# Row stage of an attention layer: the projection as three products of rounded and remaining parts

## The edit

The projection matrix and the turned tokens are each kept as two tiles of type float32r: a rounded part and what remains (value minus rounded part). The projection of 128 tokens becomes three products added in PSUM: rounded tokens with rounded matrix, rounded tokens with remaining matrix, remaining tokens with rounded matrix; each streams 192 columns and has 128 tokens as weights. ScalarE writes the rounded tokens, VectorE subtracts them from PSUM to make the remaining ones, and the PSUM buffer is free after that subtraction. All copies of row products go to ScalarE. The set-up makes the two matrix parts on VectorE and the rows of ones and zeros on GpSimd.

```diff
-        tt = sb("tt", [C + 1, 2, TR_W * 128])
+        w1_hi = sb("w1_hi", [C + 1, CH], F32R)
+        w1_lo = sb("w1_lo", [C + 1, CH], F32R)
+        tt_hi = sb("tt_hi", [C + 1, 2, TR_W * 128], F32R)
+        tt_lo = sb("tt_lo", [C + 1, 2, TR_W * 128], F32R)
...
-            nc.gpsimd.memset(tt[C:C + 1, :, :], 1.0).then_inc(set_up, 1)
+            ones = h[C:C + 1, 0, 0:TR_W * 128]
+            nc.gpsimd.memset(ones, 1.0).then_inc(set_up, 1)
+            pool.wait_ge(set_up, 5)
+            for slot in range(2):
+                nc.gpsimd.tensor_copy(tt_hi[C:C + 1, slot, :], ones).then_inc(set_up, 1)
+                pool.wait_ge(set_up, 2 * slot + 6)
+                nc.gpsimd.tensor_tensor(tt_lo[C:C + 1, slot, :], ones, ones, ALU.subtract).then_inc(set_up, 1)
+                pool.wait_ge(set_up, 2 * slot + 7)
...
             def project(q, i):
-                pe.wait_ge(t_free, NS * q + i + 3)
+                pe.wait_ge(hi_ready, NS * q + i + 1)
                 pe.wait_ge(h_ready, NS * q + i + 1)
                 pe.sem_inc(begun, 1)
                 for j in range(TR_W):
-                    at = CH * (j % 2)
-                    last = nc.tensor.matmul(ph[:, i % 2, j // 2, at:at + CH], tt[:, i % 2, 128 * j:128 * (j + 1)],
-                                            w1[:, :], start=True, stop=True)
+                    tokens, at = slice(128 * j, 128 * (j + 1)), CH * (j % 2)
+                    out = ph[:, i % 2, j // 2, at:at + CH]
+                    nc.tensor.matmul(out, tt_hi[:, i % 2, tokens], w1_hi[:, :], start=(j % 2 == 0), stop=False)
+                    nc.tensor.matmul(out, tt_hi[:, i % 2, tokens], w1_lo[:, :], start=False, stop=False)
+
+                pe.wait_ge(t_free, NS * q + i + 3)
+
+                pe.sem_inc(begun, 1)
+                for j in range(TR_W):
+                    tokens, at = slice(128 * j, 128 * (j + 1)), CH * (j % 2)
+                    last = nc.tensor.matmul(ph[:, i % 2, j // 2, at:at + CH], tt_lo[:, i % 2, tokens], w1_hi[:, :],
+                                            start=False, stop=(j % 2 == 1))
                 last.then_inc(h_full, 1)
             def rows(q, i):
                 pe.wait_ge(h_ready, NS * q + i + 3)
-                if i % 2:
-                    pe.wait_ge(even_kept, UNITS * q + i // 2 + 1)
-                else:
-                    pe.wait_ge(odd_kept, UNITS * q + i // 2 + 1)
+                pe.wait_ge(f_free, NS * q + i + 1)
...
             def keep_tokens(q, i):
                 act.wait_ge(t_full, NS * q + i + 5)
-                nc.scalar.activation(tt[0:C, i % 2, :], pt[0:C, i % 2, :], ACT.Copy).then_inc(t_free, 1)
+                act.wait_ge(h_full, NS * q + i + 1)
+                act.sem_inc(begun, 1)
+                nc.scalar.activation(tt_hi[0:C, i % 2, :], pt[0:C, i % 2, :], ACT.Copy).then_inc(hi_ready, 1)
             def relu(q, i):
-                act.wait_ge(h_full, NS * q + i + 1)
+                act.wait_ge(h_full, NS * q + i + 3)
...
-                nc.scalar.activation(segment(i), pf[:, :, 0:HALF_W], ACT.Copy).then_inc(even_kept, 1)
+                nc.scalar.activation(segment(i), pf[:, :, 0:HALF_W], ACT.Copy).then_inc(f_free, 1)
             def step(q, i, more):
                 if i + 1 < NS or more:
                     keep_tokens(q, i + 1)
                 relu(q, i)
-                if i % 2:
+                if i:
                     keep_rows(q, i - 1)
...
-            def keep_rows(q, i):
-                dve.wait_ge(f_full, NS * q + i + 1)
-                nc.vector.tensor_copy(segment(i), pf[:, :, 0:HALF_W]).then_inc(odd_kept, 1)
+            def low_part(q, i):
+                dve.wait_ge(hi_ready, NS * q + i + 1)
+                dve.wait_ge(h_full, NS * q + i + 1)
+                dve.sem_inc(begun, 1)
+                nc.vector.tensor_tensor(tt_lo[0:C, i % 2, :], pt[0:C, i % 2, :], tt_hi[0:C, i % 2, :].bitcast(F32),
+                                        ALU.subtract).then_inc(t_free, 1)
             def step(q, i, more):
                 n, b = i // 2, i % 2
                 if n + 1 < UNITS or more:
                     normalise(q, n + 1, b)
+                if i + 1 < NS or more:
+                    low_part(q, i + 1)
                 if n + 3 < UNITS or more:
                     stats(q, n + 3, b)
-                if i and i % 2 == 0:
-                    keep_rows(q, i - 1)
```

More of the change, by code:

```diff
@@ L859, in attention_rows @@
         t_full, t_free = sem("t_full"), sem("t_free")
+        hi_ready = sem("hi_ready")
         h_full = sem("h_full")
@@ L862, in attention_rows @@
         f_full = sem("f_full")
-        even_kept, odd_kept = sem("even_kept"), sem("odd_kept")
+        f_free = sem("f_free")
         seg_stored = [sem(f"seg_stored{slot}") for slot in range(SEG_SLOTS)]
@@ L891, in store @@
             def store(q, g):
-                sp.wait_ge(even_kept, UNITS * q + g + 1)
-                sp.sem_inc(begun, 1)
-                sp.wait_ge(odd_kept, UNITS * q + g + 2)
+                sp.wait_ge(f_free, NS * q + 2 * g + 3)
                 sp.sem_inc(begun, 1)
@@ L932, in _ @@
             pool.wait_ge(set_up, 4)
-            nc.gpsimd.memset(tt[C:C + 1, :, :], 1.0).then_inc(set_up, 1)
+            ones = h[C:C + 1, 0, 0:TR_W * 128]
[6 more added lines that the diff above has]
+                pool.wait_ge(set_up, 2 * slot + 7)
             for slot in range(SEG_SLOTS):
                 pool.sem_inc(seg_stored[slot], 64)
-            pool.wait_ge(set_up, 5)
             def moments(q, n):
@@ L974, in _ @@
             pe.wait_ge(loaded, 16 * len(PRE))
-            pe.wait_ge(set_up, 5)
-            pe.wait_ge(fold, 3)
+            pe.wait_ge(set_up, 9)
+            pe.wait_ge(fold, 5)
             def transpose(q, i):
@@ L1038, in _ @@
         def _(act):
-            act.sem_inc(t_free, 2)
             act.sem_inc(h_ready, 2)
-            act.wait_ge(set_up, 5)
+            act.sem_inc(f_free, 1)
+            act.wait_ge(set_up, 9)
             def keep_tokens(q, i):
                 act.wait_ge(t_full, NS * q + i + 5)
-                nc.scalar.activation(tt[0:C, i % 2, :], pt[0:C, i % 2, :], ACT.Copy).then_inc(t_free, 1)
+                act.wait_ge(h_full, NS * q + i + 1)
+                act.sem_inc(begun, 1)
+                nc.scalar.activation(tt_hi[0:C, i % 2, :], pt[0:C, i % 2, :], ACT.Copy).then_inc(hi_ready, 1)
             def relu(q, i):
-                act.wait_ge(h_full, NS * q + i + 1)
+                act.wait_ge(h_full, NS * q + i + 3)
                 nc.scalar.activation(h[:, i % 2, :].rearrange("p (j n) -> p j n", j=2), ph[:, i % 2, :, 0:2 * CH],
@@ L1077, in _ @@
                 step(PAIRS // U - 1, i, False)
+            keep_rows(PAIRS // U - 1, NS - 1)
         @block.vector
         def _(dve):
-            dve.sem_inc(odd_kept, 1)
+            dve.sem_inc(t_free, 2)
+            dve.sem_inc(h_full, 2)
             def stats(q, n, b):
@@ L1141, in _ @@
                         .then_inc(fold, 1)
+                    dve.wait_ge(fold, 3)
+                    nc.vector.tensor_copy(w1_hi[:, :], w1[:, :]).then_inc(fold, 1)
+                    dve.wait_ge(fold, 4)
+                    nc.vector.tensor_tensor(w1_lo[:, :], w1[:, :], w1_hi[:, :].bitcast(F32), ALU.subtract).then_inc(fold, 1)
                 if n == 1:
@@ L1144, in _ @@
                         normalise(0, 0, b)
+            low_part(0, 0)
             step(0, 0, True)
@@ L1150, in _ @@
                 step(PAIRS // U - 1, i, False)
-            keep_rows(PAIRS // U - 1, NS - 1)
 def attention_columns(nc, w, fwd, back, matrices_loaded, inv2, rows_in, cols_out):
```

## What the kernel has to compute

```python
def _L1_attn_ref(x, w1, bn1_gamma, bn1_beta, bn1_mean, bn1_var, r, i, rb, ib, w2, ...):
    h = jnp.einsum('bnc,hc->bnh', x, w1)                 # 96 -> 192 channels
    h = jax.nn.relu(_bn(h, bn1_gamma, bn1_beta, bn1_mean, bn1_var))
    X = jnp.fft.fft(h, axis=1, norm='ortho')
...
t = t + _L1_attn_ref(_ln_t(t), ...)                      # _ln_t: layer norm over 96 channels
```

## The kernel as it stood

| what | value |
|---|---|
| median of 3 runs | 3418.55 us (3411.22 to 3424.55) |
| the profiled execution | 3428.48 us, span 3426.3 us |
| the row stage, 1985 to 2353 us of the span | 368.00 us |
| busy in it: PE, PEld | 350.95, 244.43 us |
| busy in it: DVE, ACT, POOL | 260.83, 222.24, 214.59 us |
| granted TensorE clock in it | 0.96 of full speed |

### Profiler output for the unedited kernel

How to read it: one execution, slowest core, us unless ns; L and a number is a source line. 1 busy time by engine, 2 the same in 40 slices (tenths; PEclk the granted TensorE clock), 3 DMA queues, 4 the chain that set the end, 5 groups by cost and what they waited for, 6 DMA issues and landing times. The chain is left out here.

```text
span 3426.3 us, 107665 instructions
## 1 busy us (share of the span) xinstructions
PE 3113.8 (91%) x39480; PEld 2487.9 (73%) x39480; DVE 2164.6 (63%) x6071; ACT 1984.4 (58%) x3233; POOL 1240.2 (36%) x1789
## 2 busy tenths in 40 slices
PE   6999999999999999999999789996999998677776
PEld 5888888888888888888888566664888888233333
DVE  3645646546556456455455376674767676799998
ACT  3555555555555555555455255564666666688887
POOL 4524424424334334244233165552000000355555
PEclk9999999999999999999999889998999999899999
DMA  2434544455265255344433586666756562967652
GB/s 85 69 60 92 82 79 94 62 92 103 46 113 87 56 94 87 69 91 72 81 65 61 99 280 200 194 173 152 175 136 154 135 156 74 235 159 167 146 126 63
DMA packets 369597, 390.75 MB, mean 114 GB/s; under 512 B 193607, under 2 KB 333995, under 8 KB 368811
## 3 DMA queue, kind: packets, MB, share of 16 engines
q1 hardware_dynamic: 369066, 383.77, 52.2%
HBM read 220.09 MB, written 163.58 MB: 112 GB/s over the span
## 5 line engine op out<-in xcount | busy, mean ns | idle before, releaser
L631 ACT ACTIVATE c_lin<-c_ph,c_coef 128x384 f32<-128x384 f32 x1152 | 719.1, 669 | 616.8 <-PE c_ph L486 613.3
L730 DVE TENSOR_TENSOR c_s<-c_lin,c_ph 128x384 f32<-128x384 f32 x1152 | 638.4, 554 | 521.4 <-ACT c_lin L631 515.5
L500 PE MATMUL c_pv<-c_w,c_s 128*64 128x96 f32 x13824 | 659.6, 250 | 0.0
L500 PEld LDWEIGHTS c_pv<-c_w,c_s 128*64 128x64 f32 x13824 | 587.4, 137 | 96.6 <-issue 96.6
L397 POOL CAST c_x_hi<-c_xn 96x384 fp32r<-96x384 f32 x384 | 192.6, 502 | 1119.6 <-ACT c_xn L623 1115.8
L481 PE MATMUL c_ph<-c_x_hi,c_w_hi 97*128 97x384 f32 x1152 | 430.0, 373 | 9.0 <-issue 7.5
L623 ACT ACTIVATE c_xn<-c_px,c_shift,c_rstd 96x384 f32<-96x384 f32 x384 | 254.2, 662 | 274.4 <-PE c_px L469 272.7
L399 POOL TENSOR_TENSOR c_x_lo<-c_xn,c_x_hi 96x384 fp32r<-96x384 f32 x384 | 385.6, 1004 | 30.8
L486 PE MATMUL c_ph<-c_x_lo,c_w_hi 97*128 97x384 f32 x1152 | 391.6, 340 | 0.7 <-issue 0.4
L482 PE MATMUL c_ph<-c_x_hi,c_w_lo 97*128 97x384 f32 x1152 | 389.0, 338 | 0.0
L481 PEld LDWEIGHTS c_ph<-c_x_hi,c_w_hi 97*128 97x128 f32 x1152 | 217.3, 189 | 145.3 <-issue 120.5
(11 more groups left out here) (143 smaller groups left out, 5407.2 us busy)
## 6 DMA issues: line engine op xcount, KB each, us to landing
rows<-r_seg SPq DMA_DIRECT2D x256, 192.0 KB, 2.9
zt<-c_u SPq DMA_DIRECT2D x384, 96.0 KB, 2.4
c_z<-zt SPq DMA_DIRECT2D x96, 384.0 KB, 6.7
m_a<-rows SPq DMA_DIRECT2D x96, 288.0 KB, 5.1
c_xl<-in_x SPq DMA_DIRECT2D x32, 768.0 KB, 5.3
c_res<-in_x SPq DMA_DIRECT2D x96, 256.0 KB, 4.2
t<-c_res SPq DMA_DIRECT2D x96, 256.0 KB, 3.1
r_t<-t SPq DMA_DIRECT2D x32, 768.0 KB, 5.2
```

What stands on the lines that cost most here:

```text
L500: last = nc.tensor.matmul(pv[SIDE * half:SIDE * (half + 1), i % 2, C * j:C * (j + 1)], s[:, i % 2, m, at:at + SIDE], w2[:, m, :], start=(m ...
L631: nc.scalar.activation(lin[:, m, :], ph[:, m, 0:BN], ACT.Identity, bias=coef[:, m, 1:2], scale=coef[:, m, 2:3]).then_inc(lin_ready, 1)
L730: nc.vector.tensor_tensor(s[:, i % 2, m, :], lin[:, m, :], ph[:, m, 0:BN], ALU.mult).then_inc(h_free, 1)
```

## On the chip

Run time went up by 0.52%.

| what | before | after |
|---|---|---|
| median of 7 runs | 3416.96 us | 3434.29 us (3429.12 to 3446.34) |
| ratio to before, 95% interval | | 1.0052 [1.0035, 1.0069] |
| the profiled execution, its span | 3428.48, 3426.3 us | 3432.84, 3429.9 us |

The kernel became slower by 17 us. The two profiled executions are only 4 us apart, because the one of before lies at the slow end of its runs (3403.69 to 3428.06 us in 23 later runs). The medians therefore say how much; the traces say where to look.

The account below looks back on a forecast made before the run. TensorE was taken to set the row stage's pace at 2.68 us a step; the projection's 0.1 us more over 128 steps adds 13 us, with a few at most for set-up, giving 3430 us, range 3390 to 3468.

Parts of the forecast that it names:

- No gain from a quarter of the column work: Row-stage projection: twelve passes with a quarter of the column work do not shrink in proportion, each loading 128 token columns.
- A step longer by 0.1 us, 13 us in all: Row-stage projection on TensorE: twelve passes of 0.117 us (1.40 us) against eight of 0.163 (1.30), over 128 steps.
- The other engines off the path: Row stage: VectorE goes from 2.04 to about 2.4 us a step, ScalarE from 1.74 to about 2.2, both below 2.7.
- VectorE's subtraction: Row stage: a new 96x512 subtraction on VectorE each step, about 0.74 us, scaled from 554 ns for 384 columns.
- The longer set-up on GpSimd: Set-up work on GpSimd: adds a few microseconds at most.
- stream as slowly as float32: Rival for the projection: rounded products with 192 columns stream at float32 speed, adding over 250 us; about one chance in ten.
- loads overlap so well: Rival for the projection: 0.08 us a pass, about 1.0 us; VectorE sets 2.45 us a step, kernel about 3390 us.

## Review

### Why the prediction was right in its time and wrong in its sum

**Time.** Predicted 3430 us, slightly slower; measured 3434.29 us, ratio 1.0052 [1.0035, 1.0069]. The direction and the size held, but by luck: about 2 us of the 17 came the way the sum said, and the rest from a cost that it did not have.

**No gain from a quarter of the column work: held.** The prediction said that twelve passes of rounded operands do not shrink in proportion, because each loads 128 columns of tokens as weights. With 192 columns streamed in both cases, passes started 0.11 us apart when 128 tokens were loaded and 0.09 us apart when 96 were; that kernel took 3400.89 us in place of 3434.29. The Trainium skill, in TensorE: Matmul & The Clock Gate, section LDWEIGHTS (loading the stationary operand), has the load's time go with its columns, as columns / 1.2 in ns; by that an estimate is 107 ns for 128 columns and 80 ns for 96. The trace agrees roughly, with 0.11 and 0.09 us; whether the load still sets the shorter pass was not separated from the streaming.

**A step longer by 0.1 us, 13 us in all: the step that failed.** A pass was put at 0.117 us, a sixteenth of 1.87 us for sixteen loads of the column stage, and measured 0.11; without the last load's own length, about 0.19 us, the same row gives 1.68 us for fifteen intervals, or 0.112. The projection grew by 0.09 us (1.40 to 1.49), but the stretch of the transposes ahead of it shrank by 0.08 (0.48 to 0.40), so the step grew from 2.68 to 2.70 us; that second stretch was not in the sum. Over 128 steps it is about 2 us of the 17.

**What cost the time instead: instructions.** The prediction had no term for it and took the steady step for the whole stage, though 128 steps of 2.68 us make 343 of the 368 us that the stage took before. The main cause is that TensorE's loop body, 32 steps with twelve passes in place of eight, is fetched anew when the loop jumps back. At the first of its two jumps 5 packets, 0.08 MB, were fetched on TensorE's instruction queue, TensorE issued nothing for 4.13 and then 3.02 us, and the step took 11.75 us; the clock was then at its lower level for about one step, and for more than two after the second jump. With the same steps written as a loop of 8, those packets were gone and the kernel took 3418.47 us, level with before (ratio 0.9999 [0.9984, 1.0014]) and 15.8 us below the changed kernel; in the profiled executions 10.3 us of this lay in the row stage (364.6 against 374.9 us). The Trainium skill, in Runtime: NRT & Kernel Launch, section Instruction fetch mechanics, says that a taken branch whose target is not in the current window of two pages forces a fetch by DMA before execution goes on, and that instructions come in blocks of 16 KiB, or 256 instructions. The trace agrees on the fetch and the blocks, with 0.08 MB in 5 packets, but not on a window of two: before the change the body of 32 steps had 1280 records of products and weight loads, and no packet came on TensorE's instruction queue around its first jump. How long a body may be was not measured. From 2060 to 2100 us, around the first jump, the three kernels of 32 steps with eight passes fetched at most one such packet, the three with twelve passes five each. The loop of 8 also moved TensorE's code, so its place was not varied alone.

**The other engines off the path: held.** VectorE's subtraction was put at 0.74 us and took 0.687; between 2100 and 2150 us after the change VectorE was busy for 2.28 us of a step of 2.70 and ScalarE for 2.09, where about 2.4 and 2.2 were forecast, and TensorE had no gap. VectorE gave up all of its copies of row products, about 0.48 us a step, and not the half that the forecast named. The longer set-up on GpSimd did not delay the stage, whose first transpose began at 1983.66 us and before the change at 1982.98. With the float32 projection put back and all other parts of the change kept, the kernel took 3407.4 us, so these parts did not make it slower.

**The rivals.** Rounded products with 192 columns did not stream as slowly as float32, which had been given one chance in ten: the passes of 0.11 us exclude that. The kernel before already spoke against it. In its convolution layer passes of rounded operands with 384 columns start 0.17 us apart, while a float32 product of 192 columns takes two passes of 0.16 us:

```profile
1003.05 0.34 PE L486 MATMUL c_ph<-c_x_lo,c_w_hi 97*128 97x384 f32 x1
1003.22 0.33 PE L481 MATMUL c_ph<-c_x_hi,c_w_hi 97*128 97x384 f32 x1
```

Nor did loads overlap so well that a pass of 128 tokens took 0.08 us, which had been priced at 3390 us.

**What stays open.** The changes do not add up: the three products alone took 3421.2 us, the rest alone 3407.4, both 3434.29, and before 3416.96. Part of it is a stall of GpSimd at its own jumps, which in these four traces only the kernel before has; one more instruction in GpSimd's set-up removed it and 5 us (3413.1 us). So the 17 us are a balance: some 16 us for TensorE's jumps and 2 for longer steps, less about 5 for GpSimd's stalls; some 4 us are left. Another part does not lie in the row stage. From the end of the last row products to the end of the program the profiled execution took 1062.8 us with the three products alone and 1071.4 with the whole change, though that code is the same; the row stage itself took 370.4 and 374.9 us. Why the later stages differ was not traced.

### What to carry to other kernels

Before trading one product of full width for several of narrow type, find what a pass is bound by: here each pass loaded 128 columns of weights and streamed 192, and twelve passes of 0.11 us took no less time than eight of 0.16. More instructions in a loop body also had a price that showed only at the jump back: look for idle time ended by "issue" there and for packets of the instruction queues, and try a shorter body where the pattern of buffers allows it, as a loop of 8 steps did here. Multiply the steady step by the number of steps as well: what the stage takes beyond that lies in steps that are not steady. Two kernels that differ by one instruction ahead of a loop differed by 5 us here (3417.96 and 3413.1 us), so changes of half a per cent need that checked.

### What the hardware showed that was not expected

- An engine's stall at a loop's jump can appear or vanish by one instruction ahead of the loop: GpSimd's three stalls of about 8 us (24.2 us in all) were gone with one more memset in its set-up, the packets of another instruction queue, q14, in the row stage fell from 38 to 23, and the median fell from 3417.96 to 3413.1 us.
- A stall of TensorE costs more than its length: after an 8 us stretch with two transposes, passes came 0.22 us apart in place of 0.11. The granted clock was 0.50 of full speed from 2086 to 2090 us, and 0.74 in the mean of the 20 us around.
- With 96 tokens as weights the rounded passes of 192 columns start 0.09 us apart, against about 0.16 us for each of the two passes of a float32 product with 192 columns.
